# A one-layer attention tower on one core: the order string of an attention step written anew

## The chip, the core and the metric

The kernel runs on one core of one Trainium2 chip. The core has five engines that each work through their own instruction stream in order: TensorE (PE in the profile, with its weight loads as PEld), VectorE (DVE), ScalarE (ACT), GpSimd (POOL) and SyncE (SP, which here only issues DMAs). They meet at semaphores. The metric is device time of one execution in microseconds (us). The kernel before takes 933.6 us (median of 3 runs, 932.96 to 934.84).

## The reference

```python
h = take(W, x)                                # 2 x 1024 tokens, 256 wide
y = layernorm(h)
qkv = y @ Wqkv.T + b                          # 16 heads of 16
mask = triu(full((1024, 1024), -10000.0), 1)  # causal
ctx = q
for _ in range(3):                            # context is the next query
    scores = einsum('bthd,bshd->bhts', ctx, k * 16 ** -0.5) + mask
    ctx = einsum('bhts,bshd->bthd', softmax(scores), v)
h = h + ctx @ out_w.T + out_b
y = layernorm(h)
h = h + sum over 8 experts of (y @ w1[e]) @ w2[e]   # no nonlinearity between
```

All inputs and the output are float32.

## The kernel before

A prologue gathers the tokens, normalises, forms q, k and v, and multiplies the experts' two matrices into one 256x256 matrix. Then come 24 attention *steps*: 3 rounds of attention over 8 groups (2 batches, 4 groups of four heads each). A step works on one group: its 1024 queries against its 1024 keys. A tail applies the output projection and the expert matrix.

Softmax needs each row's maximum before the exponential, so scores are computed twice:

- *Row units* (word `A`, 38 in a step): PE multiplies 128 queries by up to 512 keys of a head (or several short pieces of several heads) in `row_scores` (L1012; L1015 adds the causal mask on the diagonal), and DVE reduces the result to a maximum (`row_max`, L803). They work one step **ahead**: step n computes the maxima of step n+1. Four PSUM banks hold the units, so PE can be at most four units ahead of DVE.
- *Key score chunks* (word `B`, 40 in a step, called B0 to B39 below): PE multiplies keys by queries (`key_scores`, L1028) with the negative maxima as three extra rows of the query operand, and ACT takes the exponential (L671). A ring of three banks holds them. On diagonal pieces POOL clears what lies above the diagonal (L568).
- *Value groups* (word `V`, 12 in a step): `values` (L1043) multiplies the exponentials by v in float32, four heads at once. The string's first two are the last two of the step before, so they are called V-2, V-1, then V0 to V9. V0 to V3 belong to the first half of the queries (T = 0).
- *Small operations*: `copy0`/`copy1` (DVE transpose of the finished half, L818), `ctx0`/`ctx1` (DVE divides by the sum, L823 and L831), `hi`, `rest`, `mid`, `low` (the context is split in three bfloat16 parts by ACT and POOL), `qt0`/`qt1` (DVE turns the parts for the next round, L843 two parts, L838 the third), `parts0`/`parts1` (POOL splits the maxima), `max0`/`max1` (PE turns the maxima of a half, L1052, and ACT copies them, L659).

The order of one step's words stands in one string, `ORDER`. `plan_step` makes it a list, and PE, DVE, ACT and POOL each walk that list and do those words that concern them. **SP does not walk it.** Its stream is written out by hand, per step:

```python
max_to_stack(s, 1)                  # 3 DMAs, L426: maxima of T=1 into the query operand
load(s.add(2))                      # 13 DMAs: q, k, v of the step after next
if has_split:                       # steps 1 to 16
    sp.wait_ge(q_rows, 2 * c.n + 4) # both qt0 and qt1 of this step
    for a in range(HG): ...         # 4 DMAs, L455: the turned parts to DRAM
# steps 17 to 23 instead: context_out(c), a wait for qt0's transpose (L851) and 8 DMAs, L436
if has_next:
    max_to_stack(s.add(1), 0)       # 3 DMAs, L426: maxima of T=0 of the NEXT step
```

And in `key_scores` the first chunk of each half waits for those DMAs:

```python
if j == 0 and ci == 0:
    pe.wait_ge(max_in[T], 48 * (s.n + 1))
```

Steps 1 to 16 are the *split* steps (the context becomes a query again), steps 17 to 23 the *final* ones. In a final step the word `qt0` stands for one DVE transpose of the whole context (L851), and `qt1` for nothing.

Of the kernel before, what the change touches and what calls it, by code (L numbers as in the profile page):

```python
# [35 lines left out]
B = 2  # L36
# [47 lines left out]
for _q in QUADS:  # L84
# [12 lines left out]


ORDER = """
    A A B B A A B B B A A B max1 V V A  # L100
    B B A copy1 B ctx0 A B A ctx1 B A A B V V
    hi A B B B A A rest B V V copy0 A A B B
    A mid A B A B A B A low parts0 B A B qt0 B
    B A A V V B A A A B qt1 B A B A B
    A B A max0 B A B V V B B A A A B B
    B A A B V V B parts1
"""


# [1031 lines left out]
```

## Time and profile before

| | |
|---|---|
| median of 3 runs | 933.6 us |
| the profiled execution | 933.07 us, of which span 931.3 us |
| PE busy | 855.4 us (92%) |
| DVE busy | 718.3 us (77%) |
| ACT busy | 543.1 us (58%) |
| POOL busy | 251.0 us (27%) |
| granted PE clock, mean | 0.974 |

The span runs from the first to the last instruction. "Busy" on PE includes the time in which a matmul drains through the array while the next one already streams. The steps fill the span from about 193 us to 890 us. The granted clock is a share of full speed: 1.0 is 2.4 GHz, 0.5 is 1.2 GHz.

### The profile page before, as it was taken

The page shows a single profiled execution, that of the slowest core. Times are in us where ns is not written, and L with a number is a line of the kernel's source. Part 1 is how long each engine was busy: PE and PEld are TensorE (multiplying, and loading weights), DVE is VectorE, ACT ScalarE, POOL GpSimd, SP SyncE. Part 2 cuts the span into 40 slices and gives each one's busy share as a digit, 9 for nine tenths or more (in the row PEclk, how much of TensorE's full clock was granted, in tenths as well). Part 3 has the DMA queues.
Part 4 walks back from the last instruction along what each step waited for, and adds up shares of the span by engine and source line. Part 5 has one row for each costly group of instructions (what it writes and reads, how often), then busy time and mean ns, then how long its engine had stood idle before and what let it go on. Part 6 is the DMA issues. An engine that isn't in the chain of part 4 may idle for free.

```text
span 931.3 us, 17206 instructions
## 1 busy us (share of the span) xinstructions
PE 855.4 (92%) x6146; PEld 429.6 (46%) x6146; DVE 718.3 (77%) x1335; ACT 543.1 (58%) x1152; POOL 251.0 (27%) x460
## 2 busy tenths in 40 slices
PE   2986867999999999999999999999999999999978
PEld 2753655754434444344444444444444344443447
DVE  1288203688899888998889988999888898888436
ACT  3253411156767666776677666766666666666641
POOL 7323210013223332333222332223331122211210
PEclk8998977999999999999999999999999999999989
DMA  8385799144466545765457644676446664450012
GB/s 274 103 261 145 199 223 234 64 58 70 76 109 97 70 82 81 109 93 75 76 87 109 91 69 81 89 109 74 84 77 89 104 76 68 78 91 14 8 26 82
DMA packets 54332, 93.22 MB, mean 100 GB/s; under 512 B 13268, under 2 KB 39144, under 8 KB 51944
## 3 DMA queue, kind: packets, MB, share of 16 engines
q1 hardware_dynamic: 47592, 73.26, 47.1%
q0 software_dynamic: 4032, 14.68, 5.8%
q10 hardware_dynamic: 2624, 4.19, 1.3%
q8 instruction: 49, 0.80, 0.4%
q14 instruction: 35, 0.29, 0.1%
HBM read 70.53 MB, written 18.87 MB: 96 GB/s over the span
## 4 chain that ended last, share of the span: by engine, by line
PE 68%; DVE 14%; ACT 8%; issue 4%; DMA 3%; SPq 2%; POOL 1%; ACTq 0%; POOLq 0%; DVEq 0%
PE ps L1043 20%; PE ps L1012 17%; PE ps L1028 16%; DVE mx L803 8%; PE ps L950 6%; ACT work L671 5%; PE ps L1015 4%; PE ps L1079 3%; DMA work<-in_L_ffn_w 2%; DVE cT L818 2%; PE ps L935 1%; DVE qst L751 1%; ACT qst L622 1%; DVE hn L728 1%; PE ps L992 1%
## 5 line engine op out<-in xcount | busy, mean ns | idle before, releaser
L803 DVE TENSOR_REDUCE mx<-ps 128x1 f32<-128x512 f32 (+3 forms) x912 | 540.9, 649 | 96.6 <-PE ps L1015 55.3
L671 ACT ACTIVATE work<-ps 128x512 f32<-128x512 f32 (+1 forms) x960 | 462.3, 563 | 199.1 <-PE ps L1028 197.9
L1012 PE MATMUL ps<-kst,qst 96*128 96x512 bf16 (+3 forms) x1152 | 315.5, 329 | 7.9 <-DVE mx L803 6.6
L1028 PE MATMUL ps<-qst,kst 99*128 99x512 bf16 (+3 forms) x1152 | 302.5, 327 | 8.0 <-ACT work L671 5.1
L568 POOL TENSOR_SCALAR_AFFINE_SELECT work<-work 128x512 f32<-128x512 f32 x192 | 127.6, 670 | 387.5 <-ACT work L671 387.3
L1043 PE MATMUL ps<-work,vst 128*32 128x512 f32 (+3 forms) x2304 | 215.8, 492 | 0.7 <-POOL work L568 0.7
L1012 PEld LDWEIGHTS ps<-kst,qst 96*128 96x128 bf16 x1152 | 111.4, 97 | 132.9 <-DVE mx L803 86.4
L1028 PEld LDWEIGHTS ps<-qst,kst 99*128 99x128 bf16 x1152 | 100.1, 97 | 149.4 <-issue 54.4
L1015 PE MATMUL ps<-mask_r,mask_l 128*128 128x128 bf16 x768 | 147.9, 219 | 0.0
L1043 PEld LDWEIGHTS ps<-work,vst 128*32 128x32 f32 x2304 | 60.2, 109 | 92.7 <-issue 48.8
L1015 PEld LDWEIGHTS ps<-mask_r,mask_l 128*128 128x128 bf16 x768 | 75.3, 98 | 15.1
L950 PE MATMUL ps<-work 128*128 128x256 f32 x256 | 63.4, 402 | 10.6 <-issue 10.6
L950 PEld LDWEIGHTS ps<-work 128*128 128x128 f32 x256 | 51.0, 204 | 19.4 <-issue 11.5
L596 ACT COPY work<-ps 128x512 f32<-128x512 f32 x32 | 18.1, 587 | 63.1 <-PE ps L935 62.6
L763 DVE TENSOR_TENSOR w<-w,ps 128x512 f32<-128x512 f32 x8 | 5.5, 687 | 47.3 <-PE ps L950 47.3
L992 PE MATMUL ps<-xT,wT 128*128 128x512 f32 x64 | 31.3, 645 | 11.1 <-ACT xT L630 11.1
L818 DVE STREAM_TRANSPOSE cT<-ps 128x512 f32<-128x512 f32 x48 | 33.9, 705 | 4.0 <-PE ps L1043 4.0
L935 PE MATMUL ps<-identf,work 128*128 128x128 f32 x128 | 22.0, 324 | 12.6 <-DMA work<-in_L_ffn_w 7.5
L577 POOL TENSOR_TENSOR qn<-crest,qn 128x512 bf16<-128x512 f32 x16 | 18.5, 1157 | 53.7 <-ACT qn L685 53.7
L859 DVE TENSOR_TENSOR h<-h,ps 128x512 f32<-128x512 f32 x16 | 10.6, 684 | 19.7 <-PE ps L1079 19.6
L992 PEld LDWEIGHTS ps<-xT,wT 128*128 128x128 f32 x64 | 12.9, 207 | 27.6 <-issue 15.2
L682 ACT CAST qn<-cn 128x512 bf16<-128x512 f32 x16 | 9.9, 617 | 26.5 <-DVE cn L831 26.5
(88 smaller groups left out, 467.9 us busy)
## 6 DMA issues: line engine op xcount, KB each, us to landing
qst<-q_parts SPq DMA_DIRECT2D x144, 128.0 KB, 6.8
kst<-k_parts SPq DMA_DIRECT2D x144, 128.0 KB, 7.4
work<-in_L_ffn_w POOLq DMA_DIRECT2D x12, 1024.0 KB, 12.8
vst<-v_ones SPq DMA_DIRECT2D x24, 512.0 KB, 10.9
q_parts<-qT SPq DMA_DIRECT2D x64, 96.0 KB, 2.0
work<-in_L_ffn_w ACTq DMA_DIRECT2D x4, 1024.0 KB, 9.6
v_ones<-vt SPq DMA_DIRECT2D x16, 256.0 KB, 3.6
q_parts<-qst SPq DMA_DIRECT2D x16, 192.0 KB, 2.8
```

The lines of the kernel that those rows point to most:

```text
L568: pool.affine_select(out=v, in_=v, compare_op=ALU.is_ge, fill=0.0, base=0, pattern=[[0, HG], [1, P]], channel_multiplier=-1).then_inc(mask ...
L671: act.activation(dst, src, ACT.Exp).then_inc(key_used, 1)
L803: dve.tensor_reduce(mx[:, heads[0]:heads[-1] + 1, i, half], src, AX.X, ALU.max).then_inc(nat_used, 1)
L818: dve.transpose(cT[:, T].rearrange("p k c -> p (k c)"), ps[:, PV_BANK, :]).then_inc(pv_copied, 1)
L935: last = pe.transpose(ps[:, (4 * e + part) % W_RING, at:at + P], w1b[:, r, kc, P * k:P * (k + 1)], identf[:])
L950: last = pe.matmul(ps[:, W_BANK[r], m * D:(m + 1) * D], w1T[:, r, k, m * P:(m + 1) * P], w2b[:, r, k, :], start=(k == 0), stop=(k == 7))
L992: last = pe.matmul(bank, wT[:, kc, a * P:(a + 1) * P], xT[:, kc, 512 * c:512 * c + 512], start=(kc == 0), stop=(kc == 1))
L1012: last = pe.matmul(o, qst[0:KS, s.u, q0:q0 + P], kst[0:KS, s.u, S * a + k0:S * a + k0 + w], start=True, stop=not diag)
L1015: last = pe.matmul(o[:, w - P:w], mask_l[:], mask_r[:], start=False, stop=True)
L1028: last = pe.matmul(ps[:, ST_BANK + unit % ST_RING, x_h * w:(x_h + 1) * w], kst[0:KM, s.u, S * a + P * j:S * a + P * (j + 1)], qst[0:KM, s. ...
L1043: last = pe.matmul(ps[32 * a:32 * a + 32, PV_BANK, off:off + w], vst[:, s.u, j, a, :], prob[:, qd % PROBS, a * pitch:a * pitch + w], start ...
L1079: last = pe.matmul(bank[:, D * r:D * (r + 1)], xT[:, kc, k * P:(k + 1) * P], w[:, kc, :], start=(kc == 0), stop=(kc == 1))
```

## The change

Only the string `ORDER` differs; it holds the same words, and the instructions of every engine are the same in number and kind. Two rows of the diff:

```diff
-    A A B B A A B B B A A B max1 V V A
+    B A A B A B A A B B V ctx0 V copy1 max1 B
 ...
-    B A A B V V B parts1
+    B B parts1 V V qt1 V B
```

What it does to the streams, at the places that the prediction speaks of:

On DVE, in a split step from `copy0` to the next step's first row unit, before (`cT` is the turned half, `mx` the row maxima, `qT` the turned query parts, `negm` the negative maxima of a half):

```order
L818 STREAM_TRANSPOSE cT<-ps 128x512 [waits ctx_ready,prob_used]
L803 TENSOR_REDUCE mx<-ps 128x4 [waits nat_ready]
L803 TENSOR_REDUCE mx<-ps 128x1 [waits nat_ready] x4
L803 TENSOR_REDUCE mx<-ps 128x2 [waits nat_ready] x2
L803 TENSOR_REDUCE mx<-ps 128x1 [waits nat_ready]
L843 STREAM_TRANSPOSE qT<-qn 128x1024 [waits scratch0,split_act]
L803 TENSOR_REDUCE mx<-ps 128x1 [waits nat_ready] x5
L838 STREAM_TRANSPOSE qT<-qn 128x512 [waits split_pool]
L803 TENSOR_REDUCE mx<-ps 128x1 [waits nat_ready] x10
L810 TENSOR_REDUCE negm<-mx 128x16 [waits max_split,nat_used]
L803 TENSOR_REDUCE mx<-ps 128x4 [waits max_neg,nat_ready]
```

and now:

```order
L818 STREAM_TRANSPOSE cT<-ps 128x512 [waits ctx_ready,prob_used]
L803 TENSOR_REDUCE mx<-ps 128x1 [waits nat_ready] x3
L803 TENSOR_REDUCE mx<-ps 128x4 [waits nat_ready]
L803 TENSOR_REDUCE mx<-ps 128x1 [waits nat_ready] x4
L803 TENSOR_REDUCE mx<-ps 128x2 [waits nat_ready] x2
L803 TENSOR_REDUCE mx<-ps 128x1 [waits nat_ready] x15
L843 STREAM_TRANSPOSE qT<-qn 128x1024 [waits scratch0,split_act]
L803 TENSOR_REDUCE mx<-ps 128x1 [waits nat_ready]
L810 TENSOR_REDUCE negm<-mx 128x16 [waits max_split,nat_used]
L838 STREAM_TRANSPOSE qT<-qn 128x512 [waits split_pool]
L803 TENSOR_REDUCE mx<-ps 128x4 [waits max_neg,nat_ready]
```

Both turns of the query parts moved from the middle of the step to its end: L838 is now the last thing that DVE does in a step, behind all 38 row maxima.

On PE, around the first key score chunk of a step (`kst` and `qst` are the key and query operands), before:

```order
L1012 MATMUL ps<-kst,qst 128x256 [waits nat_used]
L1015 MATMUL ps<-mask_r,mask_l 128x128
L1012 MATMUL ps<-kst,qst 128x256
L1015 MATMUL ps<-mask_r,mask_l 128x128
L1028 MATMUL ps<-qst,kst 128x512 [waits key_used,max_in0]
L1028 MATMUL ps<-qst,kst 128x512 [waits key_used]
```

and now:

```order
L1043 MATMUL ps<-work,vst 32x384 [waits mask_done,key_used]
L1043 MATMUL ps<-work,vst 32x384 x3
L1028 MATMUL ps<-qst,kst 128x128 [waits key_used]
L1028 MATMUL ps<-qst,kst 128x128
L1028 MATMUL ps<-qst,kst 128x512 [waits key_used,max_in0]
L1012 MATMUL ps<-kst,qst 128x128 [waits nat_used,stack_in2]
L1015 MATMUL ps<-mask_r,mask_l 128x128
```

The chunk that waits for the maxima of T = 0 (`max_in0`) is now the first instruction of a step on PE, ahead of the step's first row unit; before, the units A0 and A1 stood ahead of it.

On SP nothing moved. Its stream in a split step, from the last load to the next step's:

```order
L418 DMA vst<-v_ones 128x1024
L455 DMA q_parts<-qT 32x3x512 [waits q_rows]
L455 DMA q_parts<-qT 32x3x512 x3
L426 DMA qst<-mrow 1x16x128 [waits key_used]
L426 DMA qst<-mrow 1x16x128 x2
L426 DMA qst<-mrow 1x16x128 [waits key_used]
L426 DMA qst<-mrow 1x16x128 x2
L416 DMA qst<-q_parts 16x2x2048 [waits scratch1,prob_used]
```

The first group of L426 carries the next step's T = 0 maxima, the second its T = 1 maxima. `q_rows` counts the two turns L843 and L838.

## Rows read from the trace of the kernel before

**Rows 1.** One split step: us; busy PE PEld DVE ACT POOL; clock, DMA share, GB/s
```profile
455.00:484.30 29.30, 28.67 (x228) 12.52 (x227) 26.57 (x48) 20.29 (x44) 9.21 (x18) 1.00 0.59 88
```

**Rows 2.** What DVE waited for in 455.0 to 484.3: us, times, longest
```profile
DVE mx L803 <- PE ps L1015: 1.7, 2, 0.8
```

**Rows 3.** Timeline of DVE, two split steps: start us, us, instruction
```profile
438.01 0.70 DVE L818 STREAM_TRANSPOSE cT<-ps 128x512 f32<-128x512 f32 x1
438.64 4.84 DVE L803 TENSOR_REDUCE mx<-ps 128x4 f32<-128x512 f32 x8
443.41 1.22 DVE L843 STREAM_TRANSPOSE qT<-qn 128x1024 bf16<-128x1024 bf16 x1
444.56 2.77 DVE L803 TENSOR_REDUCE mx<-ps 128x1 f32<-128x512 f32 x5
447.25 0.69 DVE L838 STREAM_TRANSPOSE qT<-qn 128x512 bf16<-128x512 bf16 x1
...
461.71 0.21 DVE L823 RECIPROCAL rden<-cT 128x16 f32<-128x16 f32 x1
...
462.30 1.28 DVE L803 TENSOR_REDUCE mx<-ps 128x1 f32<-128x512 f32 x2
```

**Rows 4.** Timeline of PE in a split step (x16 is two value groups)
```profile
458.65 0.86 PE L1043 MATMUL ps<-work,vst 128*32 128x256 f32 x16
459.44 0.34 PE L1012 MATMUL ps<-kst,qst 96*128 96x384 bf16 x1
...
460.50 0.38 PE L1012 MATMUL ps<-kst,qst 96*128 96x512 bf16 x1
460.72 0.22 PE L1015 MATMUL ps<-mask_r,mask_l 128*128 128x128 bf16 x1
...
472.05 1.92 PE L1043 MATMUL ps<-work,vst 128*32 128x512 f32 x16
```

**Rows 5.** Timeline of SP's issues in split steps
```profile
447.97 1.95 SPq L455 DMA_DIRECT2D q_parts<-qT  x4
450.04 1.77 SPq L426 DMA_DIRECT2D qst<-mrow  x3
...
459.25 2.41 SPq L426 DMA_DIRECT2D qst<-mrow  x3
...
477.29 2.59 SPq L455 DMA_DIRECT2D q_parts<-qT  x4
```

**Rows 6.** Timeline of SP's issues in final steps
```profile
737.17 5.13 SPq L436 DMA_DIRECT2D xT<-ctxT  x8
...
766.32 5.47 SPq L436 DMA_DIRECT2D xT<-ctxT  x8
```

**Rows 7.** Line L426: issue time in ns (min/median/max), and issue to landing
```profile
L426 SPq DMA_DIRECT2D qst<-mrow x144: 502/589/1767, 187.9 to 869.1; - x144
...
DMA to landing us min/median/max: 1.6/1.7/2.9
```

**Rows 8.** What SP waited for: us in total, times, longest
```profile
SPq L455 <- DVE qT L838: 157.5, 16, 10.1
SPq L430 <- DVE ctxT L851: 65.6, 8, 13.4
```

**Rows 9.** Timeline of PE, two restarts after idle time [us idle, releaser]
```profile
90.30 9.97 PE L992 MATMUL ps<-xT,wT 128*128 128x512 f32 x16 [8.24 <-ACT xT L630]
...
121.85 0.47 PE L935 MATMUL ps<-identf,work 128*128 128x128 f32 x1 [4.15 <-DMA work<-in_L_ffn_w]
```

**Rows 10.** The 8 us behind each of four restarts, columns as rows 1
```profile
90.30:98.30 8.00, 8.00 (x12) 3.42 (x13) 2.77 (x7) 3.07 (x6) 0.00 (x0) 0.64 0.96 279
121.85:129.85 8.00, 8.00 (x34) 7.01 (x35) 0.00 (x0) 2.34 (x4) 0.70 (x1) 0.69 1.05 188
140.89:148.89 8.00, 8.00 (x42) 6.71 (x43) 2.44 (x4) 0.00 (x0) 0.00 (x0) 0.81 1.07 189
159.93:167.93 8.00, 8.00 (x33) 6.18 (x34) 2.58 (x4) 0.00 (x0) 0.00 (x0) 0.72 0.55 198
```

More of the change, by code:

```diff
@@ L99 @@
 ORDER = """
-    A A B B A A B B B A A B max1 V V A
[L101 to L105, printed above, removed]
-    B A A B V V B parts1
+    B A A B A B A A B B V ctx0 V copy1 max1 B
+    A B A A ctx1 B A B B V B A B A A B
+    B B V V V B copy0 A B B A A A B parts0 B
+    A A B V A B A B B A A B hi A B A
+    B rest A V A max0 B A B A A mid B B low A
+    A B A V B A B A B A B A A qt0 B A
+    B B parts1 V V qt1 V B
 """
```

## The prediction, written before the changed kernel ran

> **What bounds the kernel now.** I read the stretches of single steps first: a split step lasts 29.3 us, PE is busy for 28.67 of them and DVE for 26.57 [rows 1], so neither has much to give, and DVE idles 2.7 us. What it waits for is PE, in pauses of 0.8 us [rows 2]: two value groups back to back (1.92 us, [rows 4]) outlast the four row units that PE may be ahead. From equal issues of SP the period is 477.29 - 447.97 = 29.32 us in a split step [rows 5] and 766.32 - 737.17 = 29.15 us in a final one [rows 6]. Next I read SP, which issues by its own list. It spends most of a step waiting: 157.5 us for 16 turns L838, 65.6 us for 8 turns L851 [rows 8]. Those two turns now fall in the middle of a step, so everything that SP does behind them is early. Last I read what PE's granted clock did after PE had been idle.
>
> **What the string gains.** Row units, chunks and value groups are spread more evenly: the twelve value groups stood in six pairs and now stand as one pair, four single ones and two runs of three, of which V1 to V3 are short. If that took away all of DVE's waiting it would be worth up to 2.7 us a step, some 63 us over 23 steps. As a bound below it is worth nothing. Of the other moves, one more run of value groups costs 0.15 us a step (worked out below), and POOL's mask of the last quad now queues behind `parts1`, which waits for the last maximum; V-1, which needs it, comes three us into the next step, so I cost it at nothing (half a us a step if it came late).
>
> **What the string costs.** The chain to follow is: turn L838 (or L851) on DVE, then SP's four (or eight) DMAs, then SP's three DMAs of the next step's T = 0 maxima, then chunk B0, which waits for them on PE. Before, L838 ends at 447.94 the third issue of maxima starts at 451.2, they land near 452.9 [rows 3, 5, 7], and the next step begins at 455.0 [rows 1], with A0 and A1 ahead of B0: hidden. Now L838 is DVE's last work of a step, and B0 is PE's first of the next. Behind B0 on PE stand A0 and all the other row units, so DVE gets nothing either, and ACT and POOL run dry. The step becomes a closed loop: from B0 round to the next B0. I add it up.
>
> PE from B0 to V3. B0 to B14 stream 6656 columns, A0 to A11 5632 and their 16 masks 2048, in all 28 times 512. A 512-column unit takes 0.22 us (460.50 to 460.72, [rows 4]): 6.2 us. Value groups: two of 256 and 128 columns take 0.79 us to the next instruction, two of 512 take 1.92, so 128 columns cost about (1.92 - 0.86)/5 = 0.21 and a run about 0.15 on top (0.79 less three times 0.21) [rows 4]. V-2 and V-1 0.79, V0 alone 0.99, V1 to V3 6 x 0.21 + 0.15 = 1.41. The turn of the maxima some 0.15, taken as one 128-column piece with its switch. Sum 9.5.
>
> DVE from B0 to `copy0`. A0 is ready at 0.85 (0.22 for B0, 0.44 for A0's 1024 columns, about 0.2 until the result is there). Then eight units of 512 at 0.60 (eight from 438.64 to 443.41), four of 384 at 0.45 (five units from 444.56 to 447.25, three of them full), `copy1` 0.63 (438.01 to 438.64), two divisions at 0.59 (461.71 to 462.30) [rows 3], 0.2 for the small reduction: 9.45. So `copy0` starts at about 9.7, with 0.1 for the semaphore and 0.1 for a possible wait of B12 for its own maxima: their third issue ends at 461.66 and they land near 462.8, 4.1 us after the value groups behind `max1` began (458.65) [rows 4, 5, 7], and the new string has about 4 us of PE work there. That wait lies between 0 and 0.5.
>
> DVE from `copy0` on: 0.63, then A12 to A36, 21 x 0.60 + 4 x 0.45 = 14.4, ends at 24.7. In a final step L851 follows, 0.69 as for L838's equal size: 25.4. In a split step L843 1.15, A37 0.60, the small reduction 0.2, L838 0.69: 27.4.
>
> SP behind it. Split: the writes take 1.95 to 2.59 us, the third issue of maxima starts 1.77 - 0.59 = 1.2 after the first, together 3.3 to 3.9 after the turn [rows 5, 7], I take 3.4, since 1.95 is the more ordinary; landing 1.7 [rows 7]; PE's start 0.1. The loop is 27.4 + 3.4 + 1.7 + 0.1 = 32.6, which is 3.3 over 29.32. Final: eight issues 5.13 to 5.47 [rows 6] and 1.2, so 6.6, then 1.7 and 0.1: 25.4 + 8.4 = 33.8, which is 4.65 over 29.15. The shortest landing and writes would take 0.2 off, the longest landing (2.9) put 1.2 on.
>
> PE's clock. PE's work of a step is 80 times 512 columns at 0.22, 36 times 128 columns of values at 0.21, seven runs at 0.15 and two turns at 0.15, 26.5 us, so it would stand idle for 6.1 us in a split loop and 7.3 us in a final one. The trace has four idle stretches of that kind behind the first 25 us, of 4.15 to 8.24 us [rows 9]; after each the granted clock of the next 8 us is 0.64 to 0.81 [rows 10], which is the lower level (0.5) for 2 x (1 - clock) x 8 = 5.8, 5.0, 3.0 and 4.5 us, 4.6 in the mean, and PE loses half of that: 1.5 to 2.9, mean 2.3. Nothing hides it, as the sums to `copy0` show: PE's 9.5 is already the longer of the two. The row units come late too.
>
> The Trainium skill (TensorE: Matmul & The Clock Gate, section "HAM oscillation — how this bites in real kernels") tells of a loop whose waits for DMAs bring PE back to the lower clock in every turn, and gives 1.67 us at the lower clock a turn in its kernel, half of it lost. By that figure the loss here would be estimated at 0.83 a step rather than 2.3, and the sum 32 us lower; the four restarts of this trace say more.
>
> **The sum.** 16 loops through split steps (B0 of steps 2 to 17) at 3.3 + 2.3 = 5.6 make 89.6; six through final steps (B0 of steps 18 to 23) at 4.65 + 2.3 = 6.95 make 41.7. Step 0 and step 23 I leave as they are: the first has no turn, the last no row units. Against the profiled execution's 933.07 (0.5 below the median of the runs) that is 933.1 + 131.3 = 1064.4. I predict 1064.
>
> **The rivals.**
> *The loop without the clock's loss.* If PE's idle stretch ends a little sooner than I think or the clock holds, 22 x 2.3 = 51 us go: 1014; with half of the smallest loss above, 0.75 a step, 1030. The page's figure belongs to this case. For it: the step of [rows 1] ran at 1.00, and the restarts that did were in the prologue, with other matmuls. Against it: even the shortest of the four, 4.15 us, did.
> *The low clock stays longer.* If the first us behind B0 are too thinly filled, or the drop lasts as long as after the longest pause (5.8 us, 2.9 lost) and landings are slow by half a us, 22 x 1.1 = 24 us come on top: 1088.
> *The even supply wins.* The place is DVE's waits of [rows 2], the price 2.7 us over 23 steps: 933 - 63 = 870. It decides if the chain over SP is not in the way, so if L838 ended at least 5.2 us before PE wants B0, at about 21 us of the step. For it: SP idles most of a step [rows 8]. Against it: 14 us of row units stand ahead of the turn on DVE now, and they can't start before PE has made them.
> *The string changes nothing.* Gains and the loop would cancel if the loop were 3 us shorter; no row speaks for that.
>
> **How the numbers follow.** The forecast 0.66, the smaller or missing loss of clock 0.19, the longer one 0.08, the even supply 0.05, no change 0.02. A measurement of this kernel can tell 0.2% from no change. Slower is then 0.93, same 0.02, faster 0.05. The forecast's own range is 1038 to 1085 (1.5 to 2.9 a step for the clock is 18 us down and 13 up, issues and landings some 8 either way). To leave out no more than 2 in 10 the range has to take in the case without the clock's loss: 1008 to 1088.
>
> **What would show it.** Right: on PE an idle time of 6 to 7 us ahead of L1028 in 22 steps, released by a DMA of the maxima; SP's L455 waiting longest for L838, and L426 following it at once instead of 3 us before its time; a granted clock of 0.5 in one or more slices of every step; periods near 35 us in split and 36 in final steps; and DVE waiting hardly at all for PE inside a step, but once for 6 to 8 us between two. Wrong: B0 starting without a wait, or with one and the clock at 1.0 all through (then the second case), or a turn L838 that ends in the middle of the step.

## The result: 15.7 per cent slower, a closed loop of 35 to 37 us a step

The changed kernel takes 1078.9 us (median of 4 runs, 1076.3 to 1087.1) beside 933.3 us of the kernel before in the same comparison: ratio 1.157 [1.151, 1.163]. The prediction was 1064, in a range of 1008 to 1088. The profiled execution took 1076.27 us, its span 1074.5.

The page of the kernel after, its head and the chain that ended last:

```profile
span 1074.5 us, 17209 instructions
...
PE 886.4 (82%) x6146; PEld 459.1 (43%) x6146; DVE 727.9 (68%) x1335; ACT 569.1 (53%) x1152; POOL 248.1 (23%) x460
...
PE 64%; DVE 13%; SPq 8%; DMA 8%; issue 4%; ACT 3%; POOL 0%; ACTq 0%; DVEq 0%; POOLq 0%
```

PE was 92% busy before and is 82% busy now, although its instructions are the same in number. SP's issues (SPq) and DMAs, which only feed the engines, make up 16% of the chain that sets the end, where they were 5% before. The clock, 0.974 in the mean before, is 0.907, and in the page's row of 40 slices it stands at 0.8 or 0.9 all through the steps.

Next PE's timeline where steps begin (start us, us, instruction, in brackets the idle time ahead of it and its releaser):

```profile
251.21 0.61 PE L1028 MATMUL ps<-qst,kst 99*128 99x512 bf16 x1 [5.43 <-DMA qst<-mrow]
...
464.96 0.61 PE L1028 MATMUL ps<-qst,kst 99*128 99x512 bf16 x1 [5.41 <-DMA qst<-mrow]
...
500.15 0.61 PE L1028 MATMUL ps<-qst,kst 99*128 99x512 bf16 x1 [5.44 <-DMA qst<-mrow]
...
784.20 0.61 PE L1028 MATMUL ps<-qst,kst 99*128 99x512 bf16 x1 [5.45 <-DMA qst<-mrow]
...
858.83 0.61 PE L1028 MATMUL ps<-qst,kst 99*128 99x512 bf16 x1 [6.75 <-DMA qst<-mrow]
...
1006.31 2.35 PE L1028 MATMUL ps<-qst,kst 99*128 99x512 bf16 x5 [6.77 <-DMA qst<-mrow]
```

There are 22 such stretches: 16 of 5.40 to 5.59 us, behind split steps, and six of 6.72 to 6.79, behind final ones. All are ahead of B0 and released by the DMA of the T = 0 maxima. Between 251.21 and 784.20 lie 15 periods, so one is 35.53 us, where it was 29.32 [rows 5]. The six from 784.20 to 1006.31 are 37.02 each, where it was 29.15 [rows 6].

By stretch, in the columns of [rows 1] and [rows 10]: one split step, one final step, and the 8 us behind three restarts:

```profile
464.96:500.15 35.19, 29.75 (x226) 13.91 (x227) 27.10 (x48) 21.43 (x44) 9.18 (x18) 0.89 0.47 73
858.83:896.28 37.45, 30.72 (x226) 14.08 (x227) 25.94 (x47) 20.51 (x42) 6.72 (x16) 0.86 0.44 65
464.96:472.96 8.00, 8.00 (x61) 4.92 (x65) 5.91 (x12) 4.66 (x10) 1.04 (x2) 0.72 0.01 3
500.15:508.15 8.00, 8.00 (x65) 4.67 (x65) 6.09 (x12) 5.16 (x11) 1.27 (x2) 0.79 0.01 3
858.83:866.83 8.00, 8.00 (x52) 4.54 (x53) 4.93 (x10) 3.91 (x8) 0.64 (x1) 0.59 0.01 2
```

A clock of 0.72 over 8 us is the lower level (1.2 GHz) for 2 x 0.28 x 8 = 4.5 us, 0.79 is 3.4 and 0.59 is 6.6. Read so behind each of the 22 restarts, it lasted 3.2 to 6.6 us, in the mean 4.9 in split and 5.3 in final steps. It begins in the gap itself, not at the same place each time:

```profile
246.00:250.90 4.90, 0.00 (x0) 0.00 (x0) 0.37 (x1) 0.19 (x1) 1.34 (x5) 1.00 0.39 83
496.70:500.15 3.45, 0.00 (x0) 0.00 (x1) 0.00 (x0) 0.00 (x0) 0.40 (x1) 0.50 0.41 89
```

In the gap ahead of the B0 at 251.21 the clock is at 1.00 until 0.3 us before it, and 6.6 us of the lower level follow behind it. In the gap ahead of 500.15 the last 3.45 us are already at 0.5, where PE has nothing to lose, and 3.4 us follow.

Last the chain of waits through the end of that split step, piece by piece (start us, us, what):

```profile
489.41 0.23 PE ps L1012
...
489.66 1.58 DVE mx L803 x3
...
492.75 1.15 DVE qT L843
493.90 0.59 DVE mx L803
...
494.69 0.63 DVE qT L838
495.32 0.02 issue
495.34 0.30 SPq L455
...
497.19 0.51 SPq L426
...
497.74 0.59 SPq L426
...
498.37 1.74 DMA qst<-mrow
500.11 0.05 issue
500.15 0.61 PE ps L1028
```

This is the loop of the prediction, closed: row maxima, the two turns, four writes L455, three DMAs L426, landing, B0. From the end of L838 to B0 it is 500.15 - 495.32 = 4.83 us. PE's last instruction ahead of the gap starts at 494.43, so PE and DVE end a step nearly together, and both then stand still for SP and a DMA. SP's own waits confirm it (us in total, times, longest; [rows 8]):

```profile
SPq L455 <- DVE qT L838: 257.0, 16, 16.3
...
SPq L430 <- DVE ctxT L851: 116.3, 8, 20.5
```

And PE's waits for maxima, in the same columns:

```profile
PE ps L1028 <- DMA qst<-mrow: 129.8, 26, 6.8
```

The 22 gaps make up nearly all of it; the other four waits are 2.4 us together, each some 12 us behind a B0, where B12 stands.

### The profile page after: what moved, and what is told of

Read it like the earlier page. It is cut to its first block, busy times and chain, and to the rows that moved or that the text cites. A ratio compares the mean times of both kernels' runs of the same rounds, so it can differ in the third digit from the quotient of the medians.

```text
span 1074.5 us, 17209 instructions
## 1 busy us (share of the span) xinstructions
PE 886.4 (82%) x6146; PEld 459.1 (43%) x6146; DVE 727.9 (68%) x1335; ACT 569.1 (53%) x1152; POOL 248.1 (23%) x460
## 4 chain that ended last, share of the span: by engine, by line
PE 64%; DVE 13%; SPq 8%; DMA 8%; issue 4%; ACT 3%; POOL 0%; ACTq 0%; DVEq 0%; POOLq 0%
PE ps L1028 18%; PE ps L1012 17%; PE ps L1043 14%; DVE mx L803 6%; DMA qst<-mrow 5%; PE ps L1015 4%; PE ps L950 4%; PE ps L1079 3%; DMA work<-in_L_ffn_w 3%; SPq L436 3%; SPq L426 3%; SPq L455 2%; DVE qT L843 2%; DVE qst L751 1%; DVE qT L838 1%
## 5 line engine op out<-in xcount | busy, mean ns | idle before, releaser
L671 ACT ACTIVATE work<-ps 128x512 f32<-128x512 f32 (+1 forms) x960 | 480.7, 555 | 320.1 <-PE ps L1028 304.0
L1028 PE MATMUL ps<-qst,kst 99*128 99x512 bf16 (+3 forms) x1152 | 330.5, 346 | 132.2 <-DMA qst<-mrow 129.8
L1012 PE MATMUL ps<-kst,qst 96*128 96x512 bf16 (+3 forms) x1152 | 347.2, 350 | 0.0
L1043 PE MATMUL ps<-work,vst 128*32 128x512 f32 (+3 forms) x2304 | 226.3, 504 | 0.7 <-POOL work L568 0.7
L1015 PE MATMUL ps<-mask_r,mask_l 128*128 128x128 bf16 x768 | 169.2, 244 | 0.0
L1012 PEld LDWEIGHTS ps<-kst,qst 96*128 96x128 bf16 x1152 | 122.6, 106 | 94.0 <-DVE mx L803 38.6
L1015 PEld LDWEIGHTS ps<-mask_r,mask_l 128*128 128x128 bf16 x768 | 86.2, 112 | 39.8 <-issue 16.5
L573 POOL TENSOR_TENSOR crest<-cn,qn 128x512 f32<-128x512 f32 x16 | 18.5, 1159 | 113.3 <-ACT qn L682 113.3
L659 ACT COPY mrow<-ps 48x128 bf16<-48x128 bf16 x48 | 12.4, 259 | 36.8 <-PE ps L1052 35.1
L831 DVE TENSOR_TENSOR cn<-cT,rden 128x256 f32<-128x256 f32 x48 | 23.4, 488 | 1.6
```

The costliest lines, as they stand in the source:

```text
L671: act.activation(dst, src, ACT.Exp).then_inc(key_used, 1)
L1012: last = pe.matmul(o, qst[0:KS, s.u, q0:q0 + P], kst[0:KS, s.u, S * a + k0:S * a + k0 + w], start=True, stop=not diag)
L1015: last = pe.matmul(o[:, w - P:w], mask_l[:], mask_r[:], start=False, stop=True)
L1028: last = pe.matmul(ps[:, ST_BANK + unit % ST_RING, x_h * w:(x_h + 1) * w], kst[0:KM, s.u, S * a + P * j:S * a + P * (j + 1)], qst[0:KM, s. ...
L1043: last = pe.matmul(ps[32 * a:32 * a + 32, PV_BANK, off:off + w], vst[:, s.u, j, a, :], prob[:, qd % PROBS, a * pitch:a * pitch + w], start ...
```

## The experiments

The theory: SP issues the T = 0 maxima behind its wait for the turns, the new string has put the turns at DVE's end of a step and B0 at PE's beginning, and so the order in SP's list closes a loop. PE's lower clock behind each gap adds to it. Rivals: the string itself is worse (its pairs, runs of value groups and masks), or the clock alone is the cost. Ratios are against the kernel before on the same chip. That kernel took 933.3 us beside the change, 936.4 beside e1, e2, e3 and e5, 937.9 beside e4, e6, e7 and e8, and 933.6 beside e9, so differences of plain times between these groups are good to some 4 us.

**The loop opened on SP (e1), and the same edit without the new string (e2).** Only SP's list changes; nothing on the other engines does:

```diff
                     load(s.add(2))
+                if has_next:
+                    max_to_stack(s.add(1), 0)
                 if has_ctx:
 ...
                     sp.sem_inc(scratch[c.u], 16 * (CWRITES - QWRITES))
-                if has_next:
-                    max_to_stack(s.add(1), 0)
```

> The new string; SP issues the next step's T=0 maxima before it waits for the turns of the query parts (or of the context), not behind them. Theory (the loop over SP's queue and the clock drop that follows from it make the whole loss): the 22 idle stretches ahead of B0 are gone, the clock stays at 1.0 in the steps, and the string shows what it is worth by itself: steps of 26.5 to 27.5 us, 870 to 895 us in all. Rival (the string itself is slower, with more runs of value groups and late turns): above 1000 us. Second rival (the loop is the loss, but an even supply gains nothing): 925 to 940.

> The old string with the same change of SP's order. Theory: in the old string the turns come early enough that the maxima are never late, so nothing changes: within 2 us of 933. Rival (SP's order is worth something by itself, whatever the string): 5 us or more off 933.

Measured: e1 898.9 us, ratio 0.960 [0.956, 0.964]; e2 936.6, ratio 1.000 [0.998, 1.003]. So the string of the change is no worse than the old one. With SP's order changed it is 4% better than the kernel before, the best of these versions, while the SP edit alone is worth nothing. From 1079 to 899, some 180 us (184 by the two ratios) hang on where three DMAs stand in SP's list. Of e1, a split step, SP's issues in it and DVE's waits in it:

```profile
410.00:437.51 27.51, 27.51 (x229) 12.69 (x227) 26.59 (x49) 21.28 (x45) 9.12 (x18) 1.00 0.62 93
```

```profile
413.41 1.74 SPq L457 DMA_DIRECT2D q_parts<-qT  x4
...
431.52 1.78 SPq L426 DMA_DIRECT2D qst<-mrow  x3
```

```profile
DVE cT L818 <- PE ps L1043: 0.3, 1, 0.3
DVE mx L803 <- PE ps L1012: 0.3, 1, 0.3
```

The three maxima go out at 431.52, 6 us ahead of the next step, and the writes of the turned parts (L457 here, two lines further down) follow a step's end without holding anyone. PE has no idle time left at a clock of 1.00. DVE is idle for 27.51 - 26.59 = 0.9 us, 0.6 of it in waits for PE, where it idled 2.7 [rows 1]. The step is shorter by as much as DVE's idle time is, 29.30 - 27.51 = 1.8 us (1.7 in the mean of 15 steps, since every fifth or sixth takes 28.3): the even supply is real. Which of the string's moves brings it was not separated; the late turns are not what does (e9).

**The turns alone moved late (e3), and with the loop open (e9).** e3 is the kernel before with two words moved to the end of its old string, SP as it was; e9 is e3 with the SP edit of e1:

```diff
-    A mid A B A B A B A low parts0 B A B qt0 B
-    B A A V V B A A A B qt1 B A B A B
+    A mid A B A B A B A low parts0 B A B B
+    B A A V V B A A A B B A B A B
 ...
-    B A A B V V B parts1
+    B A qt0 A B V V qt1 B parts1
```

> The old string; only qt0 and qt1 moved to where the new string has them (qt0 behind A36, qt1 behind the last value group but ahead of the step's end). Theory: these two words alone close the loop, so 22 idle stretches of 4 to 6 us ahead of B0 and a clock drop behind each: 1040 to 1080 us. A0 and A1 stand ahead of B0 in this string, so a little less than the new string's. Rival (the loss needs the whole new string): 925 to 945.

> The old string with its two turns late (the third experiment, 1116 us), and SP issuing the maxima first. Theory (the loop was the whole loss there too, and a turn in the middle of a step costs its 1 us of PE's supply, as in the new string with early turns, so late is better where nothing waits for it): 16 split steps at 0.5 to 1 us less than before, 920 to 930. Rival (the old string has its own use for the turns in the middle, late ones cost): 940 or more.

Measured: e3 1116.3 us, ratio 1.192 [1.186, 1.197]; e9 932.2, ratio 0.999 [0.997, 1.000]. Two words make the old string slower than the whole change did, and opening the loop takes all of it back, so the late turns cost nothing by themselves. The size of e3 was missed, by 36 us and more. A step of it, its B0, DVE's longest waits of a step, and the 8 us behind B0:

```profile
440.67:477.97 37.30, 31.31 (x226) 13.40 (x227) 26.69 (x48) 20.43 (x44) 9.17 (x18) 0.87 0.45 69
477.97:485.97 8.00, 8.00 (x46) 4.06 (x47) 3.41 (x7) 4.30 (x10) 0.81 (x2) 0.59 0.01 2
```

```profile
477.97 1.03 PE L1028 MATMUL ps<-qst,kst 99*128 99x512 bf16 x2 [5.42 <-DMA qst<-mrow]
```

```profile
447.28 1.29 DVE L803 TENSOR_REDUCE mx<-ps 128x1 f32<-128x384 f32 x2 [1.84 <-PE ps L1015]
...
468.11 2.48 DVE L803 TENSOR_REDUCE mx<-ps 128x1 f32<-128x512 f32 x4 [1.81 <-PE ps L1012]
```

The gap ahead of B0 is the same as in the change, 5.42 us. The rest of the step is longer. DVE waits for PE for 1.84 and 1.81 us in it, each time behind one of the old string's pairs of value groups on PE (445.28 to 446.72 and 465.49 to 467.35), and the lower clock lasts 2 x 0.41 x 8 = 6.6 us behind this B0, 6.1 in the mean of e3's split steps against 4.9 in the change. So the new string is worth 1.8 us a step inside the loop as well (37.35 against 35.53, means of 15); how much of it is the pairs and how much the clock was not separated.

**The clock by itself (e5).** PE is given 22 more matmuls of 512 columns ahead of B0's wait, from step 2 on. They write the bank that B0 then overwrites:

```diff
-                if j == 0 and ci == 0:
-                    pe.wait_ge(max_in[T], 48 * (s.n + 1))
                 if unit >= ST_RING:
                     pe.wait_ge(key_used, unit - ST_RING + 1)
+                if j == 0 and ci == 0:
+                    if T == 0 and s.n >= 2:
+                        for _ in range(22):
+                            pe.matmul(ps[:, ST_BANK + unit % ST_RING, 0:512], kst[0:KS, s.u, 0:P],
+                                      qst[0:KS, s.u, 0:512], start=True, stop=True)
+                    pe.wait_ge(max_in[T], 48 * (s.n + 1))
```

> The new string with its loop; from step 2 on PE runs 22 extra matmuls of 512 columns (4.8 us, results overwritten) in the idle stretch ahead of B0, behind which it then still waits for the maxima. It adds work to no wait: B0 comes when the maxima have landed, 5.4 us or more after PE ran dry. Theory (the clock drop costs half of its 3.3 to 6.5 us behind each restart, 2.5 us a step on average): clock 1.0 through the steps, 22 x 2.5 = 55 us less than the new string, about 1024 us. Rival (the lost clock is hidden by DVE's work): 1070 to 1085.

Measured: 1030.4 us, ratio 1.099 [1.093, 1.105]. A split step of it, and PE ahead of B0:

```profile
462.00:495.10 33.10, 32.15 (x249) 14.68 (x247) 26.31 (x48) 21.11 (x45) 9.11 (x18) 1.00 0.51 76
```

```profile
478.62 4.91 PE L1027 MATMUL ps<-qst,kst 96*128 96x512 bf16 x22
484.48 0.39 PE L1032 MATMUL ps<-qst,kst 99*128 99x512 bf16 x1 [0.95 <-DMA qst<-mrow]
```

B0 is L1032 here. With the gap filled down to 0.95 us the clock stays at 1.00 and the step is 33.10 instead of 35.53. So the clock is 2.4 us of a step and some 49 us of the whole (1078.9 to 1030.4; 54 by the two ratios). That leaves 131 of the 180 for the waiting itself. Behind two of the six gaps of final steps the clock still fell (0.79 in the 8 us from 785 on), so 49 is a little low.

**The turns early, SP untouched (e4).** The small operations from `hi` to `qt1` go back among the row units of mid step; value groups, chunks and units stay in the new order. Two of six rows:

```diff
...
-    B rest A V A max0 B A B A A mid B B low A
-    A B A V B A B A B A B A A qt0 B A
...
+    A qt0 B A B A V A max0 B A B A qt1 A B
+    B A A B A V B A B A B A B A A B
...
```

> The new string with SP's order untouched; hi, rest, mid, low, qt0 and qt1 moved back to the places among the row units that they had in the old string (qt0 behind A22, qt1 behind A27). Theory (the late turns close the loop, and nothing else of the string costs anything): the same time as with the maxima first, 899 us, within 6. Rival (SP's order has to be changed, early turns alone don't free the maxima): above 1000.

Measured: 912.5 us, ratio 0.972 [0.968, 0.976]. The loop opens from this side too, which again puts the cost on the order of turns and maxima. But it is 11 (by the ratios) to 14 us behind e1, and above what was expected (899, within 6). A split step, a final step, and DVE where the next split step begins:

```profile
424.00:452.52 28.52, 28.17 (x229) 12.40 (x228) 26.38 (x49) 21.39 (x45) 9.05 (x18) 1.00 0.56 89
711.29:738.83 27.54, 27.54 (x230) 12.67 (x226) 25.25 (x48) 20.35 (x43) 6.84 (x17) 1.00 0.56 88
```

```profile
451.35 2.82 DVE L803 TENSOR_REDUCE mx<-ps 128x4 f32<-128x512 f32 x5 [1.66 <-PE ps L1015]
```

The final steps are as short as e1's (27.54 against 27.51); the split steps are 1.0 us longer, and sixteen of these make up the difference. In a split step DVE, rid of the turns, is done early and waits 1.66 us for the next step's first units, while the turns' 1.9 us (1.24 and 0.69) stand in mid step, among row units. Behind the last row unit DVE has nothing to reduce, so there the turns would cost it nothing once the loop is open. That is read from these lines; no run moves the two turns of e1 by themselves.

**Units ahead of B0 (e8).** The first ten words become `A A A A B B B A B B`, SP untouched:

```diff
-    B A A B A B A A B B V ctx0 V copy1 max1 B
+    A A A A B B B A B B V ctx0 V copy1 max1 B
```

> The new string with its loop, its first ten words changed from B A A B A B A A B B to A A A A B B B A B B: four row units stand ahead of B0 and run in the idle stretch. Theory (what stands behind B0 on PE is part of the loop, 3072 columns of these units at 1.3 us at full clock and 2.6 at the lower level): 22 x 1.3 to 2.6 less than the new string's 1079, so 1020 to 1050. Rival (the loop is B0's wait and DVE's row units alone, and the order of the first words doesn't matter): 1070 to 1085.

Measured: 1049.4 us, ratio 1.118 [1.113, 1.122]. One B0:

```profile
426.57 1.44 PE L1028 MATMUL ps<-qst,kst 99*128 99x512 bf16 x3 [4.05 <-DMA qst<-mrow]
```

Four units on PE shorten the gap from 5.4 to 4.05 us and the split period by 1.1 us (34.41 in the mean of 15). PE may run only four units ahead of DVE, so more than this can't be had from B0's place: 1078.9 - 1049.4 = 29.5 us, a small part of the 180.

**Fewer runs of value groups (e6, e7).** On e1, V0 joined to V1 to V3 (e6), and V4 paired with V5 besides (e7):

```diff
-    A B A A ctx1 B A B B V B A B A A B
-    B B V V V B copy0 A B B A A A B parts0 B
+    A B A A ctx1 B A B B B A B A A B
+    B B V V V V B copy0 A B B A A A B parts0 B
```

> The new string with the maxima first, and V0 moved behind B14 to stand in one run with V1 to V3: six runs of value groups in place of seven. Theory (PE is the bound of that kernel, busy without a pause at 27.51 us a step, and each run of value groups costs it 0.25 us in and out): 24 x 0.25 = 6 us less than 899, 893. Rival (a run costs what I had worked out before, 0.15): 895 to 896. Rival (a later V0 makes ACT or DVE wait and that costs as much): 899 or more.

> As the run before, and V4 moved behind A24 to stand in a pair with V5: five runs. Theory: 12 us less than 899, 887. Rival (the pair outlasts the row units that DVE has in hand, as in the old string, and the gain goes into a wait): 893 or more.

Measured: e6 903.4 us, ratio 0.964 [0.960, 0.968]; e7 913.3, ratio 0.973 [0.969, 0.977]. Neither beats e1, and the gains that the two were expected to bring did not come. e7 is slower than e1 by more than the noise; e6 is not (its interval overlaps that of e1, [0.956, 0.964]). PE in e6 ahead of the joined run, and in e1 at that place:

```profile
420.97 0.22 PE L1015 MATMUL ps<-mask_r,mask_l 128*128 128x128 bf16 x1
421.30 0.28 PE L1028 MATMUL ps<-qst,kst 99*128 99x128 bf16 x2
```

```profile
420.06 0.22 PE L1015 MATMUL ps<-mask_r,mask_l 128*128 128x128 bf16 x1
420.12 0.38 PE L1012 MATMUL ps<-kst,qst 96*128 96x512 bf16 x1
```

A mask takes 0.06 us to the next instruction in e1 and 0.33 at 420.97 in e6: PE waits there, for the most part within what the record still counts as busy. The chain of waits of e6 says what for:

```profile
420.64 0.61 ACT work L671
421.25 0.05 issue
421.30 0.28 PE ps L1028 x2
```

The chunk at 421.30 starts when ACT's exponential ends. The chunks have three banks, and with V0 gone from between them they come faster than ACT empties these. This is the last rival of e6's expectation, shown at one place of a step; that it makes up all that was lost is not shown. The usual split step is 27.64 us in e6 and 27.95 in e7 against 27.51, and what e7 loses was not taken apart.

What a run costs, from PE in e1 around a single value group (x8):

```profile
429.12 0.38 PE L1028 MATMUL ps<-qst,kst 99*128 99x512 bf16 x1
429.34 0.38 PE L1012 MATMUL ps<-kst,qst 96*128 96x512 bf16 x1
429.65 1.07 PE L1043 MATMUL ps<-work,vst 128*32 128x512 f32 x8
```

A 512-column matmul takes 0.22 us to the next start, but 0.31 ahead of a run. This 0.09 comes on top of the 0.15 within the run that the prediction counted.

## Why the prediction was right, point by point

**The mechanism.** The chain from L838 or L851 over SP to B0 was right in every link, and so were most of its marks: 22 waits released by the maxima, L426 at once behind L455, the lower clock behind every restart (in stretches too short for a slice of the page, which shows 0.8 or 0.9), DVE idle once a step for 6.3 us. Two marks were off: the gaps of split steps are 5.4 us where 6 to 7 were expected, since PE's work of a step is longer than the sum had it, and in a final step DVE idles longer than the 6 to 8 us expected (8.8 at 822.94). e1, e3 and e9 show that it is the order of SP's list behind late turns, and nothing else in the string, that costs. The rival *the even supply wins* did not come true, but its gain is real: 2.7 us a step as a bound, 1.8 by e1. Its condition, a turn that ends by about 21 us of the step, does open the loop (e4), but it is not the only way: with the maxima issued ahead of the wait the turns may stay late (e1).

**The size.** Against the profiled execution of before the span grew by 143.2 us, where 131.3 were predicted. The terms, in the prediction's order:

| term | predicted, us | measured, us |
|---|---|---|
| B0 to `copy0`, with the clock (step from 464.96) | 12.0 | 12.1 |
| B0 to the end of L838 (step from 464.96) | 29.7 | 30.35 |
| L838 to the next B0 (SP, landing; step from 464.96) | 5.2 | 4.8 |
| split loop with the clock (mean of 15) | 34.9 | 35.53 |
| the same without the clock (e5) | 32.6 | 33.10 |
| clock's share of a split step | 2.3 | 2.4 |
| B0 to the end of L851 (step from 821.44) | 27.7 | 29.3 |
| L851 to the next B0 (step from 821.44) | 8.4 | 8.1 |
| final loop with the clock (mean of 6) | 36.1 | 37.02 |

The mis-sized terms are the path on DVE behind `copy0` and the clock of the final steps. Behind `copy0` the sum had DVE run free. But the chain above goes on along PE until 489.64 and turns to DVE only 5.7 us before the end, so PE sets the pace there; its work of a step is 27.51 us, by e1, and not the 26.5 of the sum. The runs are part of that: seven at 0.15 us were counted, and the 0.09 in the matmul ahead of each makes 0.6 of the missing 1.0. The matmul ahead of each of the two turns of the maxima holds 0.1 longer too (430.65 to 430.97 in e1), 0.2 more; the rest was not taken apart. In a final step PE was at the lower clock for 5.3 us rather than 4.6 in the mean, 6.3 in the one of the table. Fifteen split loops at 0.63 and six final ones at 0.92 make +15.0. Against that, B0 of step 2 comes only 0.7 us later than before (251.21 against 250.51) where 5.6 was counted, -4.9. Three things are in this. The first loop took 33.10 us against 29.31, 3.8 and not 5.6: B0 of step 1 (218.10) has no gap ahead of it and no lower clock behind it. Step 0 was 0.5 shorter. And B0 of step 0 came 2.6 earlier (190.95 against 193.55), in part because A0 and A1 no longer stand ahead of it, in part by luck: in the six other runs with the new string it comes anywhere between 188.5 and 194.3. The tail is 1.3 longer, with the 22nd stretch of the lower clock in it: 131.3 + 11.4 = 142.7.

**The clock.** The four restarts of the prologue [rows 10] gave 4.6 us at the lower level, the 22 of the steps 4.9 and 5.3: the level lasted as long behind these gaps as behind those, although other matmuls followed. The smaller loss by the Trainium skill (TensorE: Matmul & The Clock Gate, "HAM oscillation — how this bites in real kernels"), 1.67 us at the lower level a turn, does not hold here; the trace shows two to four times that, and e5 measures 2.4 us a step where the skill's figure gave an estimated 0.83. What the Trainium skill says there of the kind of loop, one that waits for DMAs in every turn and so never keeps its clock, this trace agrees with.

**The other rivals.** The longer low clock (1088) came true by a small part, some 0.15 us a split step and 0.35 a final one. B12's wait for its own maxima, put at 0 to 0.5 us a step, was mostly none: it is the 2.4 us of the four waits beside the 22 gaps, 0.42 to 0.96 each.

## What to carry to other kernels

An engine that issues by a fixed list is part of the order, though no word of the order names it: before work is moved to the end of a step, look at what stands behind its wait in every queue, and at what the next step's first instruction needs. Here three DMAs that had been ready for long stood behind a wait that had nothing to do with them, and moving them ahead of it turned a loss of 15.7% into a gain of 4.0%. And once PE has no idle time left, as in e1, a saving on PE counts only if the engines that empty its banks keep up: e6 and e7 saved runs of value groups and gained nothing, and in e6 PE waits for ACT where a run was saved.

## What the runs showed of the hardware that was not expected

- The lower clock lasted between 3.2 and 6.6 us behind gaps that differ by 0.2 us within split or final steps, so its length behind a gap can't be read from the gap alone: part of it falls into the gap, where it costs nothing. In e3, with a gap of 5.42 us, it was 6.6 and in the change's step at 500.15, with 5.44, 3.4.
- Filling the gap with 22 matmuls that nobody needs made the kernel 49 us faster than leaving PE idle.
- A run of float32 value groups between bfloat16 matmuls costs more than what it takes itself: the matmul ahead of it holds 0.09 us longer.
- PE shown as busy is not PE at its peak: of the 0.27 us that PE waits behind the mask at 420.97 in e6, only 421.30 - 420.97 - 0.22 = 0.11 are idle in the record, since the mask's record of 0.22 us goes on long after the 0.06 at which the next matmul can start.
